# Two conditional layers on one core: W0 loaded in 1 KB runs, x transposed from contiguous columns

## The chip, the cores and the metric

The kernel runs on one core of a Trainium2 chip. The metric is the device time of one execution in microseconds. The times of before are of three runs; one more execution was profiled.

## The reference

Each of the 32 batch entries picks one of 64 matrices for the first layer and one of 8 for the second. Cut to what is computed (all float32; x is 32 x 64 x 256, the matrices are 256 x 256):

```python
W0, b0 = L0_weight[itok_B_2_61], L0_bias[itok_B_2_61]
x = x + einsum('bli,bio->blo', x, W0) + b0[:, None, :]
W1, b1 = L1_weight[itok_B_0_7], L1_bias[itok_B_0_7]
x = x + einsum('bnh,boh->bno', x, W1) + b1[:, None, :]
```

## The kernel before

Two batch entries of 64 rows make a pair of 128 rows, two pairs make a duo; there are 16 pairs and 8 duos. Everything stays in SBUF: x in `x_all`, the 32 picked matrices of the first layer in `w0_all`, the 8 matrices of the second, transposed once, in `w1_T`.

SyncE issues the loads on one queue, in an order written out by hand (L164 to L194): x of a duo (`load_x`, L137, 256 KB), the two W0 of a pair (`load_w0`, L152, one load of 256 KB for each batch entry, picked by its id), and the 8 W1 in four loads. from duo 2 on the order is x 2, W0 3, W0 4, W0 5, x 3, x 4, W0 6, W0 7, x 5, W0 8, x 6, W0 9, x 7, W0 10 to W0 15. Behind the loads, on the same queue, SyncE waits for results and issues the stores (`store`, L159).

The first product sums over 256 inputs, two parts (k) of 128. Its operands must have the same input in the same partition: `w0_rows` (L49) lays rows 2p and 2p + 1 of W0 into partition p, one run of 2 KB in DRAM, and so part k is the rows 2p + k. `transpose_x` (L411) takes the matching columns of x, every second one from k on (`k:D:K`, L420), four transposes for a duo, by TensorE into a bank of PSUM. ScalarE copies the bank to `xT_ring`. `multiply_w0` (L435, matmuls at L444) makes the product of a pair, in eight matmul records (float32 takes two for each of the four instructions); it waits for the copy, for both W0 of the pair and for a free half of PSUM.

VectorE adds x, TensorE transposes the sum (`transpose_x1`, L449, contiguous columns), VectorE adds the first bias on the way back to SBUF, and `multiply_w1` (L466) makes the second product from `w1_ring`, into which ScalarE copies the picked W1. The order of TensorE's work is written out by hand too (L486 to L555). Its last part: the products with W0 of pairs 14 and 15, the transposes of the turns 7 to 10, and the seven products with W1 of pairs 9 to 15.

Of the kernel before, what the change touches and what calls it, by code (L numbers as in the profile page):

```python
# [14 lines left out]
P = 128  # L15
# [7 lines left out]
def two_conditional_layers(nc, x, ids, w0, w1, tables_in, out):  # L23
# [9 lines left out]

    B, L, D = x.shape
    C, S = w0.shape[0], w1.shape[0]
    K = D // P
    PAIRS = B // 2
    DUOS = PAIRS // 2  # L40
    BLOCK = 32
    BLOCKS = D // BLOCK
    TABLE = tables_in.shape[0]
    W1_LOAD = 2
    assert 2 * L == P and D == K * P and K == 2 and B == 32 and S == 8 and TABLE <= P and PAIRS == BLOCK // 2

    x_pairs = x.rearrange("(j h) l d -> j (h l) d", h=2)
    out_pairs = out.rearrange("(j h) l d -> j (h l) d", h=2)
    w0_rows = w0.rearrange("c (p k) o -> c p k o", k=K)  # L49
    w1_rows = w1.rearrange("s (p m) h -> p s m h", m=K)  # L50

    with ExitStack() as ctx:
        def sbuf(name, shape, dtype=F32):
            return ctx.enter_context(nc.sbuf_tensor(name, shape, dtype))
# [13 lines left out]
        b0_cols = sbuf("b0_cols", [P, PAIRS, K, 2])  # L68
        sum_cols = sbuf("sum_cols", [P, BLOCKS, BLOCK])
        warm = sbuf("warm", [P, D], BF16)  # L70
# [7 lines left out]
        x_all = sbuf("x_all", [P, PAIRS, D])  # L78
# [10 lines left out]
        xT_bank = [ps_xT, ps_xT, ps_xT, ps_w1[2], ps_xT, ps_xT, ps_w1[2], ps_xT]  # L89
# [45 lines left out]
        @block.sync  # L135
        def _(sp):
            def load_x(j):  # L137
                sp.dma_start(x_all[:, 2 * j:2 * j + 2, :],  # L138
                             x_pairs[2 * j:2 * j + 2].rearrange("j p d -> p j d")
                             ).then_inc(x_loaded[j], 16)  # L140

            def load_w1(i):
                group = slice(i * W1_LOAD, (i + 1) * W1_LOAD)
                sp.dma_start(w1_nat[:, group], w1_rows[:, group]).then_inc(w1_loaded[i], 16)  # L144

            def categories(quad):
                _, cats = nc.values_load_multi_w_load_instructions(  # L147
                    id_rows[0:1, 0, 8 * quad:8 * quad + 8], engines=[SP_ENGINE],
                    min_val=0, max_val=C - 1, skip_runtime_bounds_check_because=IDS_IN_RANGE)
                return cats  # L150

            def load_w0(pair, cats):  # L152
                for h in range(2):
                    b = 2 * pair + h
                    sp.dma_start(w0_all[:, b],  # L155
                                 w0_rows[bass.ds(cats[b % 8], 1)].rearrange("c p k o -> (c p) k o")
                                 ).then_inc(w0_loaded[pair], 16)

            def store(first, last):  # L159
                sp.wait_ge(out_ready, last)  # L160
                sp.dma_start(out_pairs[first:last].rearrange("j p d -> p j d"),
                             out_all[:, first:last, :]).then_inc(out_stored, 16)

            load_x(0)  # L164
            for i in range(4 // W1_LOAD):
                load_w1(i)
            sp.wait_ge(ids_loaded, 16)
            cats = categories(0)
            load_w0(0, cats)
            for i in range(4 // W1_LOAD, S // W1_LOAD):  # L170
                load_w1(i)
            load_x(1)
            load_w0(1, cats)
            load_w0(2, cats)
            load_x(2)
            load_w0(3, cats)
            cats = categories(1)
            load_w0(4, cats)
            load_w0(5, cats)
            load_x(3)  # L180
            load_x(4)
            load_w0(6, cats)
            load_w0(7, cats)
            load_x(5)
            cats = categories(2)
            load_w0(8, cats)
            load_x(6)
            load_w0(9, cats)
            load_x(7)
            load_w0(10, cats)  # L190
            load_w0(11, cats)
            cats = categories(3)
            for pair in range(12, PAIRS):
                load_w0(pair, cats)  # L194
            for j in range(DUOS - 1):
                store(2 * j, 2 * j + 2)
            store(PAIRS - 2, PAIRS - 1)
            store(PAIRS - 1, PAIRS)
            sp.wait_ge(out_stored, 16 * (DUOS + 1))
# [92 lines left out]
        def _(dve):  # L292
# [41 lines left out]
            def spread_sum(pair):  # L334
                nc.vector.transpose(  # L335
                    out_all[:, pair, :].rearrange("p (c i) -> p c i", i=BLOCK),
                    sum_cols[:, :, pair:pair + 1].to_broadcast([P, BLOCKS, BLOCK])
                    ).then_inc(sums_spread, 1)
# [12 lines left out]
            nc.vector.tensor_copy(b0_cols[:, :, :, :], ps_b0.rearrange("p k (e h) -> p e k h", h=2)).then_inc(b0_ready, 1)  # L351
            nc.vector.transpose(sum_cols[:, :, :], ps_sums.rearrange("p (c i) -> p c i", i=BLOCK)
                                ).then_inc(sums_turned, 1)
# [56 lines left out]
        def _(pe):  # L410
            def transpose_x(j):  # L411
                pe.wait_ge(x_loaded[j], 16)
                if j == 3:
                    pe.wait_ge(w1_by_act, 4)
                elif j:
                    pe.wait_ge(xT_ready, (1, 2, 2, 3, 5, 4, 6)[j - 1])
                for k in range(K):
                    for u in range(2):
                        col = (2 * k + u) * P
                        last = nc.tensor.transpose(xT_bank[j][:, col:col + P], x_all[:, 2 * j + u, k:D:K],  # L420
                                                   identity[:, :])
                last.then_inc(xT_filled, 1)

# [63 lines left out]
            keep_warm(WARM_UP)  # L487
            pe.wait_ge(identity_ready, 1)
            transpose_x(0)
            pe.wait_ge(ones_ready, 1)  # L490
            pe.wait_ge(ids_floated, 1)
# [10 lines left out]
            for k in range(K):  # L502
                last = nc.tensor.matmul(ps_b0[:, k, :], tables[0:C, k * P:(k + 1) * P],
                                        hot[0:C, :, 0, :].rearrange("r h e -> r e h"), start=True, stop=True)
# [8 lines left out]
            for s in range(6, S):  # L513
                transpose_w1(s)
            transpose_x(1)
            multiply_w0(1)
            multiply_w1(0)
            multiply_w0(2)
            transpose_x1(1)
            transpose_x(2)  # L520
            transpose_x1(2)
            multiply_w1(1)
# [62 lines left out]
```

## Time and profile before

| | us |
|---|---|
| median of 3 runs | 53.32 |
| lowest and highest | 52.97 and 53.34 |
| the profiled execution | 52.57 |
| its span, first to last instruction | 50.8 |

The profile lists what each engine did. PE is TensorE's matmuls, PEld its weight loads (they overlap the matmuls), SPq is SyncE's issuing of transfers. Times within the span count from its start. A chain of waits goes back from the last instruction to what released it, at each step. The granted clock of TensorE was 1.00 in every stretch.

### The profile page before, as it was taken

How to read it: one execution, taken by the hardware profiler on the slowest of the kernel's cores; microseconds unless marked ns; L12 is line 12 of the kernel's file. 1: busy time of each engine (PE TensorE's matmuls, PEld its weight loads, DVE VectorE, ACT ScalarE, POOL GpSimd, SP SyncE). 2: the span in 40 equal slices, each digit the busy share in tenths (PEclk: the TensorE clock that was granted, in tenths of full speed). 3: DMA queues.
4: the chain of work that ended last, by engine and by line, in shares of the span. 5: the costliest groups of instructions: out<-in, count | busy, mean ns of one | idle time of the engine just before them, and what ended most of it. 6: DMA issues, size and time to landing. Idle time of an engine off the chain costs nothing.

```text
span 50.8 us, 1188 instructions
## 1 busy us (share of the span) xinstructions
PE 46.1 (91%) x379; PEld 32.8 (65%) x379; DVE 29.2 (58%) x71; ACT 24.6 (48%) x44; POOL 12.6 (25%) x24
## 2 busy tenths in 40 slices
PE   1999998899599999999999999999999999999900
PEld 1667876489375866667666598666666586576400
DVE  1100255567856786696456846369696899636330
ACT  0650534044497399607869149950805300994000
POOL 3300000031005041555050550008288280000000
PEclk9999999999999999999999999999999999999999
DMA  0499999999999999999999999999994000056263
GB/s 0 69 288 400 389 390 381 392 372 388 375 375 386 387 374 360 382 379 373 373 374 370 382 386 389 394 376 386 376 377 170 35 13 0 4 202 206 101 209 103
DMA packets 10168, 14.84 MB, mean 292 GB/s; under 512 B 866, under 2 KB 5042, under 8 KB 10162
## 3 DMA queue, kind: packets, MB, share of 16 engines
q1 hardware_dynamic: 10064, 14.68, 81.4%
q10 hardware_dynamic: 98, 0.08, 0.8%
q8 instruction: 3, 0.05, 0.4%
q14 instruction: 3, 0.02, 0.1%
HBM read 12.67 MB, written 2.10 MB: 291 GB/s over the span
## 4 chain that ended last, share of the span: by engine, by line
PE 68%; DMA 14%; SPq 9%; issue 2%; DVE 1%
PE ps_prod L476 28%; PE ps_prod L444 26%; DMA w_all<-in_w 14%; PE ps_xT L420 4%; SPq L144 4%; PE ps_x1T L462 3%; PE ps_turn L462 3%; SPq L155 3%; PE ps_turn L420 2%; SPq L138 2%; SPq L147 1%; PE ps_xT L462 1%; DVE out_all L331 1%
## 5 line engine op out<-in xcount | busy, mean ns | idle before, releaser
L247 ACT ACTIVATE w_ring<-w_T 128x512 f32 x30 | 16.7, 620 | 8.4 <-PE ps_prod L476 7.6
L217 POOL TENSOR_TENSOR out_all<-out_all,x_ring 128x256 f32<-128x256 f32 x16 | 11.7, 731 | 28.4 <-DVE out_all L335 27.6
L444 PE MATMUL ps_prod<-w_all,xT_ring 128*64 128x256 f32 x128 | 15.7, 381 | 0.8 <-DMA w_all<-in_w 0.8
L476 PE MATMUL ps_prod<-w_ring,x1T_ring 128*64 128x256 f32 x128 | 15.6, 382 | 0.0
L444 PEld LDWEIGHTS ps_prod<-w_all,xT_ring 128*64 128x64 f32 x128 | 9.2, 137 | 5.4 <-issue 1.3
L476 PEld LDWEIGHTS ps_prod<-w_ring,x1T_ring 128*64 128x64 f32 x128 | 9.2, 136 | 4.4 <-issue 1.0
L315 DVE TENSOR_TENSOR x_ring<-ps_prod,x_all 128x256 f32<-128x256 f32 x16 | 6.8, 425 | 5.4 <-PE ps_prod L444 4.9
L331 DVE TENSOR_TENSOR out_all<-ps_prod,out_all 128x256 f32<-128x256 f32 x16 | 6.8, 423 | 5.0 <-PE ps_prod L476 4.5
L335 DVE STREAM_TRANSPOSE out_all<-sum_cols 128x256 f32<-128x256 f32 x16 | 7.0, 435 | 0.0
L227 ACT ACTIVATE xT_ring<-ps_xT 128x512 f32<-128x512 f32 x6 | 3.6, 594 | 5.0 <-PE ps_xT L420 5.0
L484 PE MATMUL ps_turn<-warm 128*128 128x256 bf16 x17 | 3.9, 406 | 1.1 <-DVE warm L340 1.1
L420 PE MATMUL ps_xT<-identity,x_all 128*128 128x128 f32 x24 | 4.0, 287 | 0.0
L420 PEld LDWEIGHTS ps_xT<-identity,x_all 128*128 128x128 f32 x24 | 3.5, 208 | 0.5 <-issue 0.4
L484 PEld LDWEIGHTS ps_turn<-warm 128*128 128x128 bf16 x17 | 2.3, 140 | 2.0 <-DVE warm L340 1.1
L321 DVE TENSOR_TENSOR x1T_ring<-ps_x1T,b_cols 128x256 f32<-128x256 f32 (+1 forms) x5 | 2.6, 513 | 0.7 <-PE ps_x1T L462 0.7
L321 DVE TENSOR_TENSOR x1T_ring<-ps_turn,b_cols 128x256 f32<-128x256 f32 (+1 forms) x5 | 2.5, 522 | 0.7 <-PE ps_turn L462 0.7
L462 PE MATMUL ps_x1T<-identity,x_ring 128*128 128x128 f32 x14 | 2.5, 285 | 0.0
L232 ACT ACTIVATE w_T<-ps_prod 128x512 f32<-128x512 f32 x2 | 1.3, 635 | 2.4 <-PE ps_prod L431 2.4
L431 PE MATMUL ps_prod<-identity,w_nat 128*128 128x128 f32 x16 | 2.2, 279 | 0.2 <-DMA w_nat<-in_w 0.2
L232 ACT ACTIVATE w_T<-ps_turn 128x512 f32<-128x512 f32 x2 | 1.3, 640 | 2.2 <-PE ps_turn L431 2.2
L347 DVE TENSOR_SCALAR hot<-ps_prod,row_index 80x128 f32<-80x128 f32 x1 | 0.3, 346 | 3.4 <-PE ps_prod L493 3.4
L462 PEld LDWEIGHTS ps_x1T<-identity,x_ring 128*128 128x128 f32 x14 | 1.5, 141 | 1.2 <-issue 1.2
(37 smaller groups left out, 24.9 us busy)
## 6 DMA issues: line engine op xcount, KB each, us to landing
w_all<-in_w SPq DMA_DIRECT2D x32, 256.0 KB, 7.9
x_all<-in_x SPq DMA_DIRECT2D x8, 256.0 KB, 9.1
w_nat<-in_w SPq DMA_DIRECT2D x4, 512.0 KB, 5.8
out<-out_all SPq DMA_DIRECT2D x7, 256.0 KB, 4.8
out<-out_all SPq DMA_DIRECT2D x2, 128.0 KB, 1.7
tables<-in_tables ACTq DMA_DIRECT2D x1, 80.0 KB, 2.9
id_rows<-in_ids ACTq DMA_DIRECT2D x1, 0.2 KB
```

What stands on the lines that cost most here:

```text
L217: nc.gpsimd.tensor_tensor(out_all[:, pair, :], out_all[:, pair, :], x1_ring[:, pair % 8, :], ALU.add).then_inc(rest_ready, 1)
L227: nc.scalar.activation(xT_ring[:, j % 4].rearrange("p k u t -> p (k u t)"), xT_bank[j][:, :], COPY).then_inc(xT_ready, 1)
L247: last = nc.scalar.activation(w1_ring[:, b % 8].rearrange("p k o -> p (k o)"), w1_T[:, bass.ds(subs[b % 8], 1)].rearrange("p a k o -> p (a ...
L315: nc.vector.tensor_tensor(x1_ring[:, pair % 8, :], ps_prod0[pair % 2][:, 0:D], x_all[:, pair, :], ALU.add).then_inc(x1_ready, 1)
L321: nc.vector.tensor_tensor(x1T_ring[:, first % 8:first % 8 + n].rearrange("p u k (h l) -> p (u k h) l", h=2), x1T_bank[turn][:, 0:n * D].re ...
L331: nc.vector.tensor_tensor(out_all[:, pair, :], ps_prod1[pair % 2][:, 0:D], out_all[:, pair, :], ALU.add).then_inc(out_ready, 1)
L335: nc.vector.transpose(out_all[:, pair, :].rearrange("p (c i) -> p c i", i=BLOCK), sum_cols[:, :, pair:pair + 1].to_broadcast([P, BLOCKS, B ...
L420: last = nc.tensor.transpose(xT_bank[j][:, col:col + P], x_all[:, 2 * j + u, k:D:K], identity[:, :])
L444: last = nc.tensor.matmul(ps_prod0[pair % 2][half, 0:D], xT_ring[:, j % 4, k, u, half], w0_all[:, 2 * pair + h, k, :], start=(k == 0), sto ...
L462: last = nc.tensor.transpose(x1T_bank[turn][:, col:col + P], x1_ring[:, pair % 8, k * P:(k + 1) * P], identity[:, :])
L476: last = nc.tensor.matmul(ps_prod1[pair % 2][half, 0:D], x1T_ring[:, pair % 8, k, half], w1_ring[:, (2 * pair + h) % 8, k, :], start=(k == ...
L484: nc.tensor.matmul(ps_w1[3][:, 0:D], warm[:, 0:P], warm[:, :], start=True, stop=True)
```

## The change

From duo 2 on (pairs 4 to 15), W0 is loaded with another layout: partition p receives the rows p and p + 128 of W0, each a run of 1 KB in DRAM, 128 KB apart, where it received the rows 2p and 2p + 1 as one run of 2 KB. The part k of the product is then the inputs k * 128 to k * 128 + 127, and x of duos 2 to 7 is transposed from contiguous columns in place of every second one. Duos 0 and 1 stay as they were. No instruction is added, removed or moved on any engine; the order of the loads and their sizes (256 KB each) are as before. In SyncE's list of instructions, a load of W0 of a later pair goes from 128x512 to 128x2x256, the shape in which a load of x stands there.

```diff
     BLOCK = 32
+    SPLIT_FROM = 2
...
     w0_rows = w0.rearrange("c (p k) o -> c p k o", k=K)
+    w0_rows_later = w0.rearrange("c (k p) o -> c p k o", k=K)
...
             def load_w0(pair, cats):
+                rows = w0_rows if pair < 2 * SPLIT_FROM else w0_rows_later
                 for h in range(2):
                     b = 2 * pair + h
                     sp.dma_start(w0_all[:, b],
-                                 w0_rows[bass.ds(cats[b % 8], 1)].rearrange("c p k o -> (c p) k o")
+                                 rows[bass.ds(cats[b % 8], 1)].rearrange("c p k o -> (c p) k o")
                                  ).then_inc(w0_loaded[pair], 16)
...
                         col = (2 * k + u) * P
-                        last = nc.tensor.transpose(xT_bank[j][:, col:col + P], x_all[:, 2 * j + u, k:D:K],
+                        cols = slice(k, D, K) if j < SPLIT_FROM else slice(k * P, (k + 1) * P)
+                        last = nc.tensor.transpose(xT_bank[j][:, col:col + P], x_all[:, 2 * j + u, cols],
                                                    identity[:, :])
```

## Rows read from the trace of the kernel before

**Rows 1.** The page: TensorE's busy time, and the DMA engines in 40 slices.
```profile
PE 46.1 (91%) x379; PEld 32.8 (65%) x379; DVE 29.2 (58%) x71; ACT 24.6 (48%) x44; POOL 12.6 (25%) x24
...
DMA  0499999999999999999999999999994000056263
```

**Rows 2.** The chain in order of time: start us, us, what.
```profile
6.32 7.25 DMA w_all<-in_w
...
13.70 1.08 PE ps_prod L444 x8
...
22.04 0.59 PE ps_x1T L462 x4
...
26.60 1.73 PE ps_prod L444 x16
...
29.19 0.68 PE ps_xT L420 x4
29.87 0.44 PE ps_x1T L462 x4
...
31.00 0.48 PE ps_xT L420 x4
...
38.53 1.73 PE ps_prod L444 x16
...
41.94 6.28 PE ps_prod L476 x56
```

**Rows 3.** Groups by line: count | busy us, mean ns | idle before, releaser.
```profile
L444 PE MATMUL ps_prod<-w_all,xT_ring 128*64 128x256 f32 x128 | 15.7, 381 | 0.8 <-DMA w_all<-in_w 0.8
...
L420 PE MATMUL ps_xT<-identity,x_all 128*128 128x128 f32 x24 | 4.0, 287 | 0.0
...
L420 PEld LDWEIGHTS ps_xT<-identity,x_all 128*128 128x128 f32 x24 | 3.5, 208 | 0.5 <-issue 0.4
L462 PE MATMUL ps_x1T<-identity,x_ring 128*128 128x128 f32 x14 | 2.5, 285 | 0.0
...
L462 PEld LDWEIGHTS ps_x1T<-identity,x_ring 128*128 128x128 f32 x14 | 1.5, 141 | 1.2 <-issue 1.2
```

**Rows 4.** SyncE's issues: W0 of pairs 5, 8; x 7; W0 12, 15 (second loads).
```profile
11.58 0.33 SPq L155 DMA_DIRECT2D w_all<-in_w  x1
...
17.76 0.33 SPq L155 DMA_DIRECT2D w_all<-in_w  x1
...
20.84 0.44 SPq L138 DMA_DIRECT2D x_all<-in_x  x1
...
25.33 0.42 SPq L155 DMA_DIRECT2D w_all<-in_w  x1
...
28.52 0.33 SPq L155 DMA_DIRECT2D w_all<-in_w  x1
```

**Rows 5.** From issue to landing of the same five transfers, in this order.
```profile
DMA to landing us min/median/max: 8.9/8.9/8.9
...
DMA to landing us min/median/max: 9.1/9.1/9.1
...
DMA to landing us min/median/max: 8.8/8.8/8.8
...
DMA to landing us min/median/max: 8.4/8.4/8.4
...
DMA to landing us min/median/max: 9.5/9.5/9.5
```

**Rows 6.** Two stretches: engines' busy us, then clock, DMA share, GB/s.
```profile
20.50:29.60 9.10, 9.10 (x82) 6.16 (x79) 6.38 (x16) 4.92 (x10) 3.88 (x6) 1.00 1.06 377
29.60:33.70 4.10, 4.10 (x39) 3.26 (x39) 1.81 (x5) 3.68 (x7) 0.36 (x1) 1.00 1.06 387
```

**Rows 7.** SyncE's issues of W0 and of x: ns min/median/max, first and last start.
```profile
L155 SPq DMA_DIRECT2D w_all<-in_w x32: 332/333/689, 3.2 to 28.5; - x32
...
L138 SPq DMA_DIRECT2D x_all<-in_x x8: 427/472/1242, 0.8 to 20.8; - x8
```

## The prediction

> **What bounds the kernel now.** I read the page first. TensorE is busy for 46.1 of the 50.8 us of the span, and the row of the DMA engines is full from about 3 us to about 38 us, then nearly empty [rows 1]. So two streams run side by side: the matrix work, and a load queue that ends some 12 us before the span does. Which of them sets the end is told by the chain of waits in order of time [rows 2]. It goes through the loads until 13.57 us (W0 of pair 1 lands), and from there to 48.2 us it is TensorE alone, without a gap. The reader should see two things in it. First, every nanosecond that TensorE's work after 13.57 us gets shorter comes off the end, as long as no operand is late. Second, the last products with W0 stand in the chain until 40.26 us (38.53 + 1.73), while the loads end near 38 us: the operands come only a little before they are used. The change makes TensorE's work shorter and the loads' longer, so the question is which margin is left.
>
> **The transposes of x.** Duos 2 to 7 are 6 x 4 transposes that now read contiguous columns. In the groups by line, a weight load of a strided x tile takes 208 ns, that of a contiguous x1 tile 141 ns; the matmul beside it is the same, 287 against 285 ns [rows 3]. The loads overlap the matmuls, so what counts is the pace in the chain: four strided transposes between other transposes take 0.47 us there (duo 7 stands there with 0.48; 2, 3, 4 and 6 have 0.47 or 0.48), four contiguous ones 0.44 us [rows 2]; that is 0.03 us for each of five duos. Duo 5 comes right after a product, where the first weight load lies open: 0.68 us, against 0.59 us for four contiguous ones in the same position; 0.09 us. Sum: 5 x 0.03 + 0.09 = 0.24 us, of which 0.09 (duos 2, 3, 4) come before pair 8's product with W0 and 0.15 after it. Nothing else of TensorE changes: the products read the same 256 columns of W0 in SBUF, and the same number of rows.
>
> The Trainium skill, Advanced Engine Details and Errata, section Memory Cachelines, says that two hits in a 16-byte line are enough to hide SBUF's access time, so float32 with a stride of 2 should be free. The 208 against 141 ns disagree, and the measurement decides. By the rule the gain would be nothing in place of 0.24 us.
>
> **The loads of W0.** Pairs 4 to 15 are 24 loads of 256 KB that become 256 runs of 1 KB in place of 128 runs of 2 KB. The trace of before has this very form: the loads of x (128 x 2 x 256, two runs of 1 KB per partition, 128 KB apart in DRAM). So their price can be read. The second load of pair 5 lands at 11.58 + 8.9 = 20.48 us, x of duo 7 at 20.84 + 8.8 = 29.64, the second load of pair 12 at 25.33 + 8.4 = 33.73 [rows 4, 5]. Between the last two lie six W0 loads in 4.09 us, 0.68 us each. Between the first two lie eight W0 loads and five x loads in 9.16 us: (9.16 - 8 x 0.68) / 5 = 0.74 us for an x load. A 256 KB load in 1 KB runs so costs 0.06 us more. A second reading: those stretches moved 377 and 387 GB/s [rows 6]; with 5 of 13 loads in short runs, the short ones run at 1 / ((1/377 - (8/13)/387) / (5/13)) = 362 GB/s, 0.724 us against 0.677: 0.05 us. Landings are read to a twentieth of a us, so I keep 0.04 to 0.08 as bounds and take **0.06 us a load**, the landings being what TensorE waits for. The queue is first in, first out, so the delays add up: pair 8 (the tenth short load) lands 0.60 us later, pair 15 (the 24th) 1.44 us later.
>
> What the queue itself does: an issue of W0 took 332 ns on SyncE, one of x 472 ns (median) and up to 1242 ns [rows 7]. Twenty-four issues get about 0.14 us longer, 3.4 us in all, or are held until the rings have room. The last W0 load was issued at 28.52 and landed 9.5 us later [rows 4, 5], so SyncE stays ahead by some 6 us. I cost this at nothing; were that lead gone, each load would wait for its own issue. The stores behind it on the same queue begin some us later, and only the last one, released by the last sum, is on the path.
>
> **The margins.** How late may W0 land? Where TensorE waited for it (pair 1) it landed at 13.57 and its product ended at 13.70 + 1.08 = 14.78 us [rows 2]: landing + 1.21. Without lateness pair 8's product ends at 26.60 + 1.73 = 28.33 and pair 15's at 40.26.
> - Pair 8 landed at 17.76 + 9.1 = 26.86 [rows 4, 5]. With 0.60 it is 27.46, its product ends at 28.67: 0.34 late.
> - The transposes of duos 5 to 7 take 0.15 back: 0.19 late.
> - Pair 15 landed at 28.52 + 9.5 = 38.02. With 1.44 it is 39.46, its product ends at 40.67: **0.41 late**, whatever TensorE saved before. The pairs between carry smaller delays; I take them as covered.
> - Behind it stand the seven products with W1 of pairs 9 to 15, 6.28 us in a row, and the transposes for them, with no wait [rows 2], so the lateness reaches the end in full.
>
> Sum: the profiled execution took 52.57 us (span 50.8). With 0.4 us more it is 53.0. The median of the runs shown, 53.32, lies 0.75 above that execution; I carry the difference over: 53.32 + 0.4 = **53.7 us**. The saving of the transposes is lost in it, since the landing, not TensorE, now sets when pair 15 starts. At the bounds: with 0.04 us a load, pair 8 ends at 26.86 + 0.40 + 1.21 = 28.47, 0.14 late, the 0.15 of the later duos cancels that, and pair 15, landing at 38.98, would end at 40.19, in time; the sum is as now. With 0.08, pair 15 lands at 39.94 and ends at 41.15: 0.9 us late.
>
> **The rivals.**
> - *The short runs cost (almost) nothing, and the transposes win.* For it: the DMA engines show a busy share of 1.06 in both stretches [rows 6], so no engine idles between short runs. Against it: the rate of 377 and the 0.74 us per x load. From (40.26 - 38.02 - 1.21) / 24 = 0.043 us a load down, pair 15 is no longer late; at nothing the gain is the whole 0.24 us: 53.1 us, faster, though by less than a per cent. The Trainium skill, DMA: Bandwidth & Descriptors, section Specifications, gives 512 B as the least transfer at line rate, by which 1 KB runs would cost nothing; that the trace shows 0.05 to 0.06 us a load speaks against it here.
> - *The loads are the bound already in the timed runs.* They are 0.75 us longer than the profiled one. If that time lies in loads that land later, the margin is used up, and the whole 24 x 0.06 = 1.44 us comes on top of 53.32: 54.8 us; with half of the margin gone, some 54.3. For it: the margin at pair 8 is only 28.33 - 26.86 - 1.21 = 0.26 us. Against it: nothing in the profiled execution waits after 13.57 us. The same side is reached by 0.08 us a load: 54.2 us.
> - *A new wait elsewhere.* x of duo 7 lands 12 x 0.06 = 0.72 us later, at 30.36, and its transposes begin in the chain at 31.00; no wait. This one I price at nothing.
>
> **How the numbers follow.** The forecast, pair 15 late by 0.1 to 0.7 us, gets 0.5 (53.4 to 54.0). The first rival gets 0.27, the second 0.2 (54.1 to 54.8), and 0.03 is left for what I don't see. About 1%, 0.53 us, is what a measurement of this kernel can tell from no change. Of the forecast's 0.5, some 0.35 lie under that and 0.15 above; the first rival is within 1% nearly whole; the second is slower. So: faster 0.05, same 0.58, slower 0.37. The range reaches from the first rival's 53.0 into the second's, 54.5; it holds cases of both signs, the likeliest one's own range is 53.4 to 54.0.
>
> **What would show it.** In the profile after: (1) weight loads of the transposes of x near 141 ns in duos 2 to 7, and four of them in 0.44 us of the chain; if they stay at 208 ns, the strided read wasn't the cause. (2) The DMA row full for 1.4 us longer, to about 39.4 us; if it still ends at 38, short runs are free. (3) The chain of waits with a piece of the W0 load that ends just before the last products with W0, and one before pair 8; TensorE's idle time for W0 [rows 3] grows from 0.8 us to between 1 and 1.6 us. If pair 15 doesn't wait, the load price was too high, and the time is at or under 53.3. The prediction is wrong if the kernel gets faster by more than 0.3 us, since the transposes hold no more, or slower by more than 1.5 us, since the loads don't.

## The result and the profile after

The changed kernel takes 53.64 us (median of 20 runs, 53.09 to 53.98), the kernel before in the same comparison 53.08 us (20 runs). The ratio is 1.0106, with a 95% interval of 1.0074 to 1.0139: 0.56 us slower. The prediction was 53.7 us within 53.0 to 54.5. The profiled execution after took 53.74 us, its span 51.9. Every ratio here is formed from the fast executions alone, those within 1.5% of the fastest of their kernel.

The page after, TensorE's busy time, the DMA engines in 40 slices and the count of packets:

```profile
PE 46.6 (90%) x379; PEld 33.1 (64%) x379; DVE 29.2 (56%) x71; ACT 24.6 (47%) x44; POOL 12.6 (24%) x24
...
DMA  0589999999999999999999999999999300065362
...
DMA packets 13240, 14.84 MB, mean 286 GB/s; under 512 B 866, under 2 KB 11186, under 8 KB 13234
```

A slice is now 1.3 us, so the loads end near 40.2 us, 2 us later than in [rows 1]. The packets under 2 KB are 11186, where they were 5042: the 6144 more are the 24 loads of 256 short runs.

The groups by line after (count | busy us, mean ns | idle before, releaser); L449 is the product with W0, L425 the transpose of x, L467 that of x1:

```profile
L449 PE MATMUL ps_prod<-w_all,xT_ring 128*64 128x256 f32 x128 | 16.4, 382 | 1.3 <-DMA w_all<-in_w 0.6 <-issue 0.3 <-ACT xT_ring L231 0.2
L425 PE MATMUL ps_xT<-identity,x_all 128*128 128x128 f32 x24 | 3.9, 290 | 0.0
...
L425 PEld LDWEIGHTS ps_xT<-identity,x_all 128*128 128x128 f32 x24 | 3.2, 166 | 0.4 <-issue 0.4
...
L425 PEld LDWEIGHTS ps_turn<-identity,x_all 128*128 128x128 f32 x8 | 0.9, 140 | 0.0
```

The bank ps_turn holds duos 3 and 6 alone: 140 ns for a contiguous weight load. The 166 ns of the other bank is a mean over 16 contiguous loads and the 8 strided ones of duos 0 and 1. Against [rows 3], the idle time ahead of the products with W0 went from 0.8 to 1.3 us.

The chain of waits after, in order of time (start us, us, what):

```profile
13.73 1.08 PE ps_prod L449 x8
...
20.30 0.86 PE ps_prod L449 x8
21.17 0.11 issue
21.27 1.08 PE ps_prod L449 x8
...
23.38 0.44 PE ps_xT L425 x4
...
24.03 0.19 issue
24.23 1.08 PE ps_prod L449 x8
...
27.04 0.86 PE ps_prod L449 x8
27.90 0.07 issue
27.98 1.08 PE ps_prod L449 x8
...
29.92 0.59 PE ps_xT L425 x4
...
39.09 0.86 PE ps_prod L449 x8
39.96 0.31 issue
40.26 1.08 PE ps_prod L449 x8
...
43.03 6.27 PE ps_prod L481 x56
```

In [rows 2] TensorE ran from 13.70 us on without a gap. Now there are four, each called "issue", before the products with W0 of pairs 5, 6, 8 and 15. Their sum is 0.68 us. Behind a gap a product takes 1.08 us in place of 0.86, since its first weight load lies open; before the change that was so at pair 6 already, so three products (5, 8, 15) cost 3 x 0.22 = 0.66 us more. Four transposes of x take 0.44 us, or 0.59 in duo 5, in place of 0.47 and 0.68: 0.26 us less over six duos. TensorE also started on pair 1 0.03 us later. The sum, 0.68 + 0.66 - 0.26 + 0.03 = 1.11 us, is within rounding what TensorE's end moved by, 1.08 us: from 41.94 + 6.28 = 48.22 [rows 2] to 43.03 + 6.27 = 49.30.

What stands behind the gaps are landings: each of the four products starts 0.1 us after the second load of its pair has landed. (The 0.2 us put down to ScalarE's copy, `ACT xT_ring`, are those before pair 6: the copy was done at 24.01 us, the load of pair 6 landed at 24.14, and the product starts at 24.23.) SyncE's issues of the second load of pairs 5, 8, 12 and 15 after, as in [rows 4]:

```profile
12.02 0.41 SPq L159 DMA_DIRECT2D w_all<-in_w  x1
...
20.88 0.66 SPq L159 DMA_DIRECT2D w_all<-in_w  x1
...
28.86 0.37 SPq L159 DMA_DIRECT2D w_all<-in_w  x1
...
33.03 0.53 SPq L159 DMA_DIRECT2D w_all<-in_w  x1
```

And from issue to landing, in the same order, as in [rows 5]:

```profile
DMA to landing us min/median/max: 9.2/9.2/9.2
...
DMA to landing us min/median/max: 7.0/7.0/7.0
...
DMA to landing us min/median/max: 6.5/6.5/6.5
...
DMA to landing us min/median/max: 7.1/7.1/7.1
```

They land at 21.2, 27.9, 35.4 and 40.1 us, where before it was 20.5, 26.9, 33.7 and 38.0: 0.7, 1.0, 1.6 and 2.1 us later. Pair 15 issued 7.1 us ahead of its landing, so SyncE is still well in front.

### The profile page after: what moved, and what is told of

The parts are those of the page before. It is cut to its first block, busy times and chain, and to the rows that moved or that the text cites. A ratio compares the mean times of both kernels' runs of the same rounds, so it can differ in the third digit from the quotient of the medians.

```text
span 51.9 us, 1188 instructions
## 1 busy us (share of the span) xinstructions
PE 46.6 (90%) x379; PEld 33.1 (64%) x379; DVE 29.2 (56%) x71; ACT 24.6 (47%) x44; POOL 12.6 (24%) x24
## 2 busy tenths in 40 slices
DMA packets 13240, 14.84 MB, mean 286 GB/s; under 512 B 866, under 2 KB 11186, under 8 KB 13234
## 4 chain that ended last, share of the span: by engine, by line
PE 67%; DMA 14%; SPq 10%; issue 3%; DVE 1%
PE ps_prod L481 28%; PE ps_prod L449 27%; DMA w_all<-in_w 14%; PE ps_xT L425 4%; SPq L147 3%; PE ps_x1T L467 3%; PE ps_turn L467 3%; SPq L159 3%; SPq L141 2%; PE ps_turn L425 2%; SPq L150 1%; PE ps_xT L467 1%; DVE out_all L335 1%
## 5 line engine op out<-in xcount | busy, mean ns | idle before, releaser
L449 PE MATMUL ps_prod<-w_all,xT_ring 128*64 128x256 f32 x128 | 16.4, 382 | 1.3 <-DMA w_all<-in_w 0.6
L449 PEld LDWEIGHTS ps_prod<-w_all,xT_ring 128*64 128x64 f32 x128 | 9.3, 136 | 6.5 <-issue 3.2
L425 PE MATMUL ps_xT<-identity,x_all 128*128 128x128 f32 x24 | 3.9, 290 | 0.0
L425 PEld LDWEIGHTS ps_xT<-identity,x_all 128*128 128x128 f32 x24 | 3.2, 166 | 0.4 <-issue 0.4
L467 PE MATMUL ps_x1T<-identity,x_ring 128*128 128x128 f32 x14 | 2.5, 285 | 0.0
L231 ACT ACTIVATE xT_ring<-ps_turn 128x512 f32<-128x512 f32 x2 | 1.2, 594 | 2.3 <-PE ps_turn L425 2.3
```

Source lines behind the costliest of these rows:

```text
L231: nc.scalar.activation(xT_ring[:, j % 4].rearrange("p k u t -> p (k u t)"), xT_bank[j][:, :], COPY).then_inc(xT_ready, 1)
L449: last = nc.tensor.matmul(ps_prod0[pair % 2][half, 0:D], xT_ring[:, j % 4, k, u, half], w0_all[:, 2 * pair + h, k, :], start=(k == 0), sto ...
L467: last = nc.tensor.transpose(x1T_bank[turn][:, col:col + P], x1_ring[:, pair % 8, k * P:(k + 1) * P], identity[:, :])
```

## Experiments

The theory: the end is set by the landing of pair 15's W0, and that is late by so much for each load in short runs. The rivals: the waits of one execution are an accident; the two parts of the change simply add; the loads are late for another reason than the length of their runs. The ratios are to the kernel before on the same chip, with 95% intervals. The edits are to the changed kernel, those of the gapped loads to the kernel before.

**The changed kernel and the kernel before once more.** No edit.

> The changed kernel as it is, for a second profile and a time beside the others. Both theories expect 1.007 to 1.014 times the kernel before, +0.4 to +0.75 us. The theory (the landing of W0 sets the end): TensorE waits for W0 before pair 15 by 0.2 to 0.4 us, and pair 15's second load lands at 39.5 to 40.2 us. The rival (one execution's accident): in a second profile the waits stand before other pairs and pair 15 has none.

> The kernel before, for a second profile. The theory expects TensorE without a wait after pair 1, pair 15's second load landing 9.2 to 9.8 us after its issue at about 38 us, and four strided transposes in 0.47 us of the chain. The rival (the changed kernel's waits are an accident of one execution) expects waits of 0.2 us or more before pairs 5, 6 or 8 here too.

The changed kernel: 1.0126 (1.0069 to 1.0183). Its second profile has gaps before pair 5 (0.56 us), pair 6 (0.25) and pair 8 (0.09) and none before pair 15, whose second load lands at 33.67 + 6.7 = 40.4 us, later than expected. The kernel before has no gap after pair 1, and TensorE ends at the same 48.22 us as in its first profile; its pair 15 lands at 28.48 + 9.3 = 37.8. So the waits belong to the change, but where they stand differs from one execution to the next. That pair 15 has no gap is what the rival expected, and the expectation of 0.2 to 0.4 us there missed: the wait had been taken earlier. What decides against an accident is that pairs 5, 6 and 8 wait again, and that none of them does in the kernel before.

**The transposes alone.**

```diff
-                rows = w0_rows if pair < 2 * SPLIT_FROM else w0_rows_later
+                rows = w0_rows
```

> x of duos 2 to 7 is transposed from contiguous columns, all W0 keep their 2 KB runs; the products of pairs 4 to 15 then pair the wrong inputs, with the same amount of work. The theory: only TensorE's work changes; four transposes take 0.44 us of the chain (0.59 in duo 5), 0.24 us less in sum, and the time is 0.15 to 0.3 us under the kernel before (ratio 0.994 to 0.997). The rival (a stride of two float32 costs nothing, and the 208 ns were hidden): ratio 1.000, four still take 0.47 us.

Measured: 0.9944 (0.9907 to 0.9981), 0.3 us faster. Its chain has the transposes at the expected pace and no gap from pair 8 to the end:

```profile
16.84 0.44 PE ps_xT L425 x4
...
29.07 0.59 PE ps_xT L425 x4
...
38.24 1.73 PE ps_prod L449 x16
...
41.65 6.28 PE ps_prod L481 x56
```

TensorE ends at 47.93, 0.29 us before the 48.22 of the kernel before; 0.04 of it is an earlier start (pair 1 at 13.66 in place of 13.70). A strided read does cost time, and without the loads' part all of it would come off.

**The loads alone.**

```diff
-                        cols = slice(k, D, K) if j < SPLIT_FROM else slice(k * P, (k + 1) * P)
+                        cols = slice(k, D, K)
```

> W0 of pairs 4 to 15 comes in 1 KB runs, x keeps its strided transposes; the products pair the wrong inputs, with the same amount of work. The theory: pair 15's landing sets the end, so the transposes' 0.24 us are lost in its wait: the same time as the changed kernel within 0.1 us, and TensorE waits about 0.15 us before pair 15 in place of 0.3. The rival (the two parts add): 0.24 us above the changed kernel.

Measured: 1.0084 (1.0043 to 1.0124), not above the changed kernel's 1.0126 and 1.0106. Its chain, at pairs 5, 6, 8 and 15:

```profile
21.13 0.45 issue
...
24.42 0.17 issue
...
28.27 0.09 issue
...
39.65 1.73 PE ps_prod L449 x16
...
43.05 6.28 PE ps_prod L481 x56
```

TensorE ends at 49.33 us, the changed kernel at 49.30. Had the parts added, the changed kernel would stand near 1.0084 - 0.0056 = 1.0028, outside its interval. So the transposes' gain is lost in waiting. The wait of 0.15 us expected before pair 15 isn't there: as in the second profile of the changed kernel, the early waits had used it up. In this profile it is pair 8's landing after which TensorE runs without a gap; pair 15's W0 (40.1 us) landed 0.4 us before its product began (39.65 + 0.86). The profiled execution, 53.81 us, is one of the longest of the 12.

**Where the split begins.** SPLIT_FROM = 3, 5 and 6 in place of 2, the 5 twice.

> The split begins at duo 3 (pairs 6 to 15, 20 short loads, 5 duos with contiguous transposes). The theory (0.056 us a load, plus the part of a landing that an instruction fetch holds up longer between short runs): no wait before pair 5, pair 15 lands 1.1 to 1.7 us later than before with a margin of 1.0, ratio 1.000 to 1.006. The rival (the whole loss is made at pair 5, by what holds up its landing): as with the split from duo 5, ratio 0.996.

> The split begins at duo 5: 12 short loads in place of 24, and 3 duos with contiguous transposes. The theory at 0.06 us a load: pair 15 lands 0.72 us later than before, under its margin of 1.03, and duos 5 to 7 save 0.15 us: 0.1 to 0.15 us under before, ratio 0.997. The theory at 0.09 us a load, as pair 15's landing in the profile after suggests (2.2 us for 24): 1.08 us later, 0.05 late: ratio 1.000 to 1.002. The rival (the time goes with the number of short loads): half of the slowdown, ratio 1.005.

> The split from duo 5 once more, to narrow its interval. The theory (duos 5 to 7 save 0.15 us, pair 15 lands just in time): ratio 0.995 to 0.998, under the kernel before. The rival (the first measurement was an accident): ratio 1.000 or above.

> The split begins at duo 6 (8 short loads, pairs 12 to 15; 2 duos with contiguous transposes). The theory: pair 15 lands 8 x 0.073 = 0.6 us later, within its margin; duos 6 and 7 save 0.07 us: ratio 0.998 to 0.999, slower than the split from duo 5, which also has duo 5's 0.09. The rival (fewer short loads are always better): faster than the split from duo 5.

Measured: from duo 3, 1.0088 (1.0049 to 1.0126); from duo 5, 0.9956 (0.9918 to 0.9994) and 0.9962 (0.9925 to 0.9999); from duo 6, 1.0014 (0.9977 to 1.0050), which tells nothing apart from no change. From duo 3 there is no gap before pair 5, and still all of the slowdown, with 0.24 us before pair 6, 0.07 before pair 8 and 0.26 before pair 15, above the expected 1.000 to 1.006: pair 5 isn't what decides. Two of the gaps:

```profile
23.84 0.24 issue
...
39.81 0.26 issue
```

From duo 5 the kernel is some 0.2 us faster than before. It lies under the split from duo 6 too, but their intervals overlap, so that order isn't shown by the times. The chain from duo 5 has duo 5's transposes at the short price and pair 15 without a gap:

```profile
29.28 0.59 PE ps_xT L425 x4
...
38.45 1.73 PE ps_prod L449 x16
...
41.86 6.28 PE ps_prod L481 x56
```

**What of a short run costs.** The kernel before, with rows 2p and 2p + 1 still side by side in DRAM, but with a gap in SBUF between the pieces of a matrix, so that a load falls into runs of 1 KB (or 512 B):

```diff
+        PIECES, GAP, GAPPED_FROM = 1 * K, 16, 4    # 2 * K for 512 B
...
+        w0_gapped = sbuf("w0_gapped", [P, B - 2 * GAPPED_FROM, PIECES, K * D // PIECES + GAP])
...
+                        into = w0_gapped[:, b - 2 * GAPPED_FROM, :, 0:K * D // PIECES]
```

> The kernel before with rows 2p and 2p + 1 of W0 still side by side in DRAM, but from pair 4 on 64 B apart in SBUF, so that a load falls into 1 KB runs by its destination; x keeps its strided transposes, and every result is as before. The theory (the length of a run is what costs, wherever the runs lie): the same as the loads alone, ratio 1.005 to 1.013, TensorE waiting for W0 of pairs 5, 6 and 8. The rival (what costs is that rows p and p + 128 lie 128 KB apart in DRAM): the loads keep 0.68 us, ratio 1.000.

> As the gapped loads, but in 512 B runs. The theory (each run costs a fixed extra, 0.056 us a load for 8 more runs on each of 16 rings, so 7 ns a run): 24 x 7 = 0.17 us more a load than 2 KB runs, pair 15 lands 4.0 us later, 3.0 us past its margin; ratio about 1.05 to 1.07. The rival (a load pays once for being split, whatever the number of pieces): as with 1 KB runs, ratio 1.005 to 1.013. A second rival (512 B is still the line rate): ratio 1.000.

With 1 KB: 1.0038 (1.0002 to 1.0074), between the two expectations of 1.005 to 1.013 and 1.000, though its interval reaches into the first. TensorE waits for W0 of pair 6, and between pairs 7 and 8, whose two products take 1.90 us in place of 1.73; pair 5 doesn't wait:

```profile
23.92 0.17 issue
...
26.90 1.90 PE ps_prod L458 x16
```

The profiled execution, 53.64 us, is the longest of the 12. The stretch from the landing of pair 6 to that of pair 11, ten W0 loads and three x loads, is the view that compares the loads (busy us of the engines, then clock, DMA share, GB/s); first the kernel before:

```profile
23.40:32.40 9.00, 9.00 (x80) 6.39 (x80) 5.09 (x13) 6.55 (x13) 2.47 (x4) 1.00 1.06 379
```

the gapped one:

```profile
24.00:33.30 9.30, 9.21 (x80) 7.08 (x82) 5.30 (x13) 6.38 (x13) 2.19 (x3) 1.00 1.09 363
```

and the changed kernel:

```profile
24.10:33.90 9.80, 9.60 (x84) 7.18 (x86) 5.45 (x13) 6.95 (x14) 2.19 (x3) 1.00 1.09 348
```

Over ten short loads the same bytes take 0.3 us more with the gap, and 0.7 to 0.8 us more in the changed kernel (from landing to landing 9.75 in place of 9.02 us): 0.03 and 0.07 to 0.08 us a load. Both have the same 13240 packets. So the theory that the length of a run is all that costs fell, and so did its rival, that only the distance in DRAM does: in this stretch less than half of the price comes with the length, and the larger part is there only where the two runs of a partition lie 128 KB apart in DRAM. This rests on one profile of the gapped kernel; the stretch itself repeats to 0.04 us in the other profiles of before and after, but the times of the gapped loads and of the loads alone (1.0084) have intervals that overlap. (The gap in SBUF differs too; it wasn't tried by itself.) The Trainium skill, DMA: Bandwidth & Descriptors, section Bandwidth (Why small descriptors are slow), puts a fixed overhead of about 3 cycles on each packet beside one for each 32 bytes; an estimate by it is 2 x 35 in place of 67 cycles for 2 KB, 4.5% of 0.68 us, 0.03 us a load. The gapped run agrees; the 0.07 to 0.08 us have another part in them.

With 512 B: 1.0611 (1.0539 to 1.0683, from two of its five runs), the number of the theory, but pair 15 lands 5.5 us later than before in place of the 4.0 expected, and the DMA engines are no longer kept as busy. Three stretches of it:

```profile
22.00:24.00 2.00, 2.00 (x19) 1.57 (x16) 1.43 (x4) 0.22 (x1) 1.16 (x2) 1.00 1.18 317
24.00:26.00 2.00, 1.71 (x16) 1.28 (x17) 0.64 (x3) 1.90 (x4) 0.30 (x1) 1.00 0.91 269
...
28.00:30.00 2.00, 1.87 (x18) 1.24 (x16) 1.12 (x5) 1.00 (x2) 0.70 (x1) 1.00 0.89 230
```

At a DMA share of 1.18, 317 GB/s move; from 24 to 42 us the share lies between 0.86 and 1.06, and the rate between 230 and 305 GB/s. SyncE's issuing holds 42% of the chain, where it holds 10% in the changed kernel:

```profile
SPq 42%; PE 33%; DMA 10%; issue 9%; DVE 1%
```

So it doesn't confirm 7 ns a run. That the queue was issued too slowly to keep the engines full is a likely reason, but no run shows it.

**The instruction fetch.** In three profiles, two of the changed kernel and that of the loads alone, pair 5's W0 lands at 21.2 to 21.8 us, 1.1 us or more later than in the run below. In each, a fetch of 16 KB of instructions (queue q8) falls just ahead. To shift it, the 16 warm-up matmuls of 256 columns become 8 of 512:

```diff
-WARM_UP = 16
+WARM_UP = 8
...
-            keep_warm(WARM_UP)
+            keep_warm(WARM_UP, 2 * D)
```

> The changed kernel with the 16 warm-up matmuls of 256 columns as 8 of 512: the same time of TensorE, 16 instructions fewer ahead of everything, so that TensorE's first fetch of 16 KB of instructions (at 19.0 us in both profiles after) comes later by some 8 matmuls, about 1 us. The theory (that fetch takes a part of one ring's time and holds up pair 5's landing): pair 5 lands by 20.3 us without a wait before it, pair 6 and pair 8 still wait, the time falls by 0.1 to 0.4 us against the changed kernel (ratio to before 1.003 to 1.010). The rival (the landing of pair 5 is late from the short runs alone): it lands at 21.2 us or later and waits as before, ratio 1.010 to 1.013.

Measured: 1.0164 (1.0109 to 1.0219). Between 18.9 and 20.2 us the changed kernel has the fetch among its transfers (packets, MB, share of 16 engines):

```profile
q1 hardware_dynamic: 458, 0.44, 103.6%
q8 instruction: 1, 0.02, 5.6%
```

With fewer instructions it comes between 21.1 and 22.4:

```profile
q1 hardware_dynamic: 456, 0.44, 103.8%
q8 instruction: 1, 0.02, 5.6%
```

Only TensorE has fewer instructions, so q8 is its queue. Pair 5 then lands at 12.24 + 7.9 = 20.1 us in place of 21.2, and there is no gap before it. That much of the theory is shown. But the time doesn't fall, though that was expected: the wait moves to pair 6, which lands at 24.3 us (24.1 in the changed kernel). TensorE stands idle before it for 0.67 us, where it was 0.19 in the changed kernel; the page has this wait under ScalarE's copy, though that was done at 23.71 us and the product starts at 24.40:

```profile
L449 PE MATMUL ps_prod<-w_all,xT_ring 128*64 128x256 f32 x128 | 16.0, 382 | 1.4 <-ACT xT_ring L231 0.7
```

The gap before pair 8 (0.11) stays, and pair 15 lands at 33.23 + 6.7 = 39.9, next to the 40.1 of the changed kernel. The fetch takes 5.6% of 16 engines for 1.3 us, 1.2 us of one of them; it decides which pair waits first, not the end. The kernel before has the same hold-up: in its first profile pair 5 lands at 20.5 us, in its second at 11.71 + 8.1 = 19.8 with the x load behind it late, and in both pair 6 lands at 23.4.

**All runs in one table.** Pair 15's landing (second load, issue plus time to landing), TensorE's end, and their difference, us:

| kernel | lands | TensorE ends | difference |
|---|---|---|---|
| before | 38.0 | 48.2 | 10.2 |
| before, again | 37.8 | 48.2 | 10.4 |
| transposes alone | 38.3 | 47.9 | 9.6 |
| from duo 6 | 38.7 | 47.9 | 9.2 |
| from duo 5 | 39.0 | 48.1 | 9.1 |
| from duo 5, again | 39.0 | 48.2 | 9.2 |
| gapped 1 KB | 39.0 | 48.7 | 9.7 |
| from duo 3 | 40.0 | 49.1 | 9.1 |
| fewer warm-ups | 39.9 | 49.1 | 9.2 |
| loads alone | 40.1 | 49.3 | 9.2 |
| changed | 40.1 | 49.3 | 9.2 |
| changed, again | 40.4 | 49.5 | 9.1 |
| gapped 512 B | 43.5 | 52.6 | 9.1 |

The prediction's margins give the same bound: landing + 1.21 for the product, and 48.22 - 40.26 = 7.96 from its end to TensorE's, 9.17 in sum. In every kernel with rows p and p + 128 in a partition the difference is 9.1 or 9.2. In the changed kernel and with the split from duo 3 a gap ends as the operand of pair 15 lands; in the second profile of the changed kernel and with fewer warm-ups the last two products with W0 take 1.77 and 1.82 us in place of 1.73. With the loads alone and with the splits from duos 5 and 6 they take 1.73: there W0 of pair 15 comes just in time, and no later. In the kernel before, in that with the transposes alone and in the gapped one the difference is larger, and this landing isn't the bound.

## Why the prediction was right, and where it missed

- **The mechanism held.** The transposes' gain was sized at 0.24 us; 0.26 was read from the chain and 0.3 measured by itself. It is lost because landings of W0, not TensorE's pace, set the end, and that is shown by the loads alone, which end with the changed kernel, and by the table. Which landing does it differs from one profile to the next: pair 15's in the first one after, pair 8's with the loads alone.
- **The price of a load was under-sized.** The step "0.06 us a load" came out at 0.07 to 0.08 in a stretch without a jump of the landings, near the upper bound it was given. That it came so near is partly luck. It was read from a stretch that starts at pair 5's landing, 20.48 us, which was already held up, with a fetch ahead of it from 17.9 us on; in the second profile of before that landing comes at 19.8 us and x of duo 7 lands at 20.69 + 9.0 = 29.7, and the same working gives (9.88 - 8 x 0.68) / 5 = 0.89 us for an x load, 0.21 more than for one of W0.
- **The first late pair was wrong.** The prediction had pair 8 as the first to wait and took the others as covered. In the profile pairs 5 and 6 wait too. Four short loads explain 0.3 us of pair 5's 0.7; the rest goes with the instruction fetch, which holds the landing up for longer than before, a term that the sum didn't have.
- **The lateness at pair 15 was under-sized in the profile.** "0.41 late" is 41.35 - 40.26 = 1.09 us between the two profiled executions. By the landing + 1.21 it follows from the 2.1 us by which pair 15 is late, in place of 1.44: 24 x 0.075 = 1.8, and some 0.3 that go with the fetch.
- **The time came out near all the same**, 53.64 against 53.7, and the 0.56 us of the medians against 0.4. Part of that is luck: the 53.32 on which the sum was set is the median of 3 runs, that of 20 is 53.08. And the profiles lie further apart than the medians, since the profiled execution of before, 52.57 us, lies below the fastest of those 20 runs, 52.63. A part of that is seen. Both profiles of before end TensorE's work at 48.22 us, but their spans are 50.8 and 51.3: SyncE waits 1.4 us for the last store in the first, as in both profiles after, and 1.8 us in the second, where a fetch falls among the last stores:

```profile
SPq L52 <- DMA out<-out_all: 1.8, 1, 1.8
```

That the fetch is the cause isn't shown: with the split from duo 5 a fetch between 46.0 and 47.5 us leaves this wait at 1.4 us. Whether the wait is all of the 0.5 us between the changes of the profile and of the median stays open too.
- **The rivals.** Short runs that cost nothing are out: 348 against 379 GB/s. Loads that are already the bound in the timed runs are out as well, since the transposes alone gain their full 0.3 us in timed runs.

## What to carry to other kernels

Where a load queue ends shortly before its last use, write down for the last load its landing, what follows the landing at the least, and the end; the margin left over is what a slower load may spend, and past it no saving on the computing engine counts. Here the trade of faster transposes for slower loads loses with 24 slow loads and wins with 12, by 0.4%. When a load's layout is changed, look for where its runs lie in DRAM too, not for their length alone.

## What the runs showed of the hardware

- Two runs of 1 KB for a partition in place of one of 2 KB cost 0.03 us a load of 256 KB where they lie side by side in DRAM (one profile), and 0.07 to 0.08 us where they lie 128 KB apart.
- A weight load of TensorE took 208 ns from float32 at a stride of two and 140 ns from contiguous ones; four such transposes took 0.47 and 0.44 us.
- TensorE's instructions arrive by DMA in pieces of 16 KB beside the kernel's own loads; one such piece put off a landing by about a microsecond in the changed kernel. The Trainium skill, Runtime: NRT & Kernel Launch, section Instruction fetch mechanics, has blocks of 16 KiB over a queue of the engine's own, with a cost that is mostly hidden; the block size agrees with the packets here (3 of them, 0.05 MB). TensorE's wait for pair 5, which went when the fetch came later, is a cost that wasn't hidden, though the end didn't move with it.
- With runs of 512 B the DMA share fell from 1.18 to as low as 0.86 and the rate from 317 to as low as 230 GB/s.
